# The place of ScalarE's decay in five of sixteen units of a selective-scan kernel

## What was changed

In units 4, 9, 10, 11 and 12 ScalarE's decay of unit j+2 is issued before the drains of that unit (Z0 and Z1 in unit 4; F0 and F1 in 9; F2, F3, T0 and T1 in 10; F4 and F5 in 11; M0 and M1 in 12), and not behind them. In the other units nothing moves. The instructions are the same ones, and those of the other engines are unchanged.

```diff
+                late = (4, 9, 10, 11, 12)
+
                 for j in range(UNITS):
 
+                    if j in late:
+                        decay_of(j + DECAYS)
                     if j == 1 and s.ahead:
                         bank = wait_filled(act, s, "X0")
...
                     if j == 13 and s.front:
                         gates(f, "M", 0, (2,))
 
-                    decay_of(j + DECAYS)
+                    if j not in late:
+                        decay_of(j + DECAYS)
 
                     if j == 3 and s.behind:
                         normalise(c, 1, res, xn2, mixed_done)
```

## What the kernel has to compute

```python
def step(h, inp):                       # over the 324 tokens
    dt_t, B_t, C_t, x_t = inp
    dA = jnp.exp(dt_t[..., None] * A)   # the "decay"
    dBx = (dt_t * x_t)[..., None] * B_t[:, None, :]
    h = dA * h + dBx
    y = jnp.einsum('bdn,bn->bd', h, C_t)
    return (h, y)
...
y = (ys + D_skip * xp) * jax.nn.silu(z)
...
h = h + attn(layernorm(h))
h = h + ffn(layernorm(h))               # 192 -> 768 -> gelu -> 192
```

## Where the time went without the edit

| what | value |
|---|---|
| time, median of 3 | 4306.86 us |
| profiled execution: time, span | 4311.07 us, 4309.3 us |
| VectorE (DVE) busy | 3839.4 us, 89% |
| GpSimd (POOL) busy | 3742.7 us, 87% |
| TensorE (PE) busy | 3703.7 us, 86% |
| ScalarE (ACT) busy | 3336.9 us, 77% |
| idle of VectorE just before its 1024 scans (L1004) | 270.0 us |
| of it, ended by ScalarE's decay (L636) | 146.7 us, 151 times |
| of it, ended by GpSimd's drive (L539) | 122.5 us, 102 times |

### Profiler output for the unedited kernel

The page is one execution under the profiler, slowest core; times in us unless marked ns, Lnnn a source line. Parts: engine busy times, 40 slices in busy tenths (PEclk is TensorE's granted clock), DMA queues, the critical chain, the costliest instruction groups (busy, mean ns, idle before and its releaser), DMA issues.

```text
span 4309.3 us, 67837 instructions
## 1 busy us (share of the span) xinstructions
PE 3703.7 (86%) x18213; PEld 2259.4 (52%) x18213; DVE 3839.4 (89%) x3768; ACT 3336.9 (77%) x6023; POOL 3742.7 (87%) x2786
## 2 busy tenths in 40 slices
PE   2688988888888889889889888888899889888886
PEld 2345555555555555555555555555555555555554
DVE  6699999999999999989989999999989989989985
ACT  1588788788787887887887788887888887887874
POOL 3698898898898899889898899899899888899884
PEclk9699899999999998988988999989988988989987
DMA  2323323323323333333323333332332332333330
GB/s 56 132 94 119 126 95 113 128 96 110 128 98 108 128 102 104 128 102 104 128 99 107 128 100 106 128 103 103 128 110 96 128 108 98 128 102 104 122 104 11
DMA packets 187985, 464.60 MB, mean 108 GB/s; under 512 B 23701, under 2 KB 97236, under 8 KB 187952
## 3 DMA queue, kind: packets, MB, share of 16 engines
q1 hardware_dynamic: 182352, 463.54, 31.9%
q0 software_dynamic: 5600, 0.67, 0.1%
HBM read 388.14 MB, written 82.18 MB: 109 GB/s over the span
## 4 chain that ended last, share of the span: by engine, by line
PE 26%; DVE 22%; issue 19%; POOL 15%; ACT 12%; DMA 5%; DVEq 1%; POOLq 0%; ACTq 0%; SPq 0%
DVE states L1004 14%; PE work L807 13%; POOL big L539 8%; PE y_ps L789 6%; ACT states L636 5%; DMA big<-u_blocks 3%; PE work L865 2%; DVE big L1014 2%; DMA u_blocks<-u 2%; DVE stats L994 2%; POOL corr L590 1%; ACT L740 1%; POOL rstd L524 1%; PE y_ps L788 1%; PE y_ps L829 1%
## 5 line engine op out<-in xcount | busy, mean ns | idle before, releaser
L539 POOL TENSOR_TENSOR big<-big,bcr 128x972 f32<-128x972 f32 x1024 | 2296.1, 2259 | 269.9 <-DMA big<-u_blocks 203.7
L1004 DVE TENSOR_TENSOR_SCAN states<-states,big 128x972 f32<-128x972 f32 x1024 | 2235.2, 2183 | 270.0 <-ACT states L636 146.7
L636 ACT ACTIVATE states<-big,A 128x324 f32<-128x324 f32 x3072 | 1464.0, 524 | 228.3 <-DVE big L1014 217.1
L1014 DVE TENSOR_TENSOR big<-states,bcr 128x972 f32<-128x972 f32 x1024 | 1192.7, 1165 | 80.4
L789 PE MATMUL y_ps<-big,fold 128*32 128x324 f32 x6144 | 915.2, 472 | 213.4 <-DVE big L1014 212.3
L807 PE MATMUL work<-xT,w_in 96*128 96x324 f32 x1536 | 641.3, 567 | 155.3 <-ACT xz L652 153.4
L807 PEld LDWEIGHTS work<-xT,w_in 96*128 96x128 f32 x1536 | 342.1, 237 | 439.7 <-issue 192.7
L789 PEld LDWEIGHTS y_ps<-big,fold 128*32 128x32 f32 x6144 | 182.4, 110 | 669.8 <-DVE big L1014 357.6
L807 PE MATMUL work<-x2T,w 96*128 96x324 f32 x1536 | 471.9, 451 | 13.2 <-ACT gT L658 12.1
L807 PEld LDWEIGHTS work<-x2T,w 96*128 96x128 f32 x1536 | 277.6, 190 | 211.3 <-issue 83.3
L829 PEld LDWEIGHTS y_ps<-w,gT 128*128 128x128 f32 x1536 | 354.7, 252 | 25.9 <-issue 12.3
(11 more groups left out here) (131 smaller groups left out, 4625.1 us busy)
## 6 DMA issues: line engine op xcount, KB each, us to landing
big<-dt_blocks SPq DMA_DIRECT2D x256, 486.0 KB, 8.3
big<-u_blocks SPq DMA_DIRECT2D x256, 486.0 KB, 7.0
bcr<-bc_rows SPq DMA_DIRECT2D x128, 648.0 KB, 5.0
img<-img_dram SPq DMA_DIRECT2D x64, 588.0 KB, 3.7
u_blocks<-u SPq DMA_DIRECT2D x192, 162.0 KB
dt_blocks<-dt SPq DMA_DIRECT2D x192, 161.5 KB
out_dram<-obuf SPq DMA_DIRECT2D x64, 147.0 KB
out_dram<-obuf SPq DMA_DIRECT2D x64, 96.0 KB
```

Source lines behind the costliest of these rows:

```text
L539: nc.gpsimd.tensor_tensor(rows3(dBx[:, r, :]), rows3(u_rep[:, chunk, :]), bcr[:, b.par, 0, q, None, :].broadcast_to([P, ROWS, NTOK]), ALU. ...
L636: last = nc.scalar.activation(states[:, buf, t], dt_rep[:, chunk, t], ACT.Exp, scale=A[:, e, q:q + 1])
L1004: nc.vector.tensor_tensor_scan(states[:, buf, 0:UNIT], states[:, buf, 0:UNIT], dBx[:, j % DRIVES, :], 0.0, ALU.mult, ALU.add).then_inc(sca ...
L1014: nc.vector.tensor_tensor(rows3(prod[:, r, :]), rows3(states[:, buf, 0:UNIT]), bcr[:, b.par, 1, q, None, :].broadcast_to([P, ROWS, NTOK]), ...
```

## Expected

VectorE was taken to bound the loop. Per batch 1.4 us lost at its end less 0.5 us from unit 4 made 0.9 us, 54 us over some 60 batches: 4360 us, shaded to 4355, range 4280 to 4400.

## Measured

The edit hardly moved the run time (+0.33%).

The changed kernel took 4328.65 us (median of 12 runs, 4326.27 to 4332.31) against 4315.84 us for the kernel before on the same chips: ratio 1.0033, 95% interval 1.0021 to 1.0044. It is slower by 0.33%, some 13 us or 0.2 us per batch. The forecast was 4355 us with a range of 4280 to 4400: the direction is right and the time lies in the range, but the loss forecast (54 us, before it was shaded) was four times the measured one.

A forecast was written before the change was run, and what follows sets the result against it.

The forecast's parts named there:

- the loss forecast (54 us, before it was shaded): Whole kernel: 0.9 us lost per batch over some 60 steady batches, 54 us, giving 4360 us, then shaded to 4355.
- Direction, and M2 behind M0's bank: Slower, chance 0.65; in unit 12 M2's matmuls, sharing M0's bank, start about 1.4 us later and take 2.53 us.
- TensorE goes on with the output products, almost no slack, so the MLP's last sum is late: Batch's end: last output group ended at 2464.95, VectorE read it at 2465.11, so the 1.4 us delay reaches VectorE.
- what the batch gives back: Per batch: 0.5 us credited for unit 4, set against the 1.4 us delay from unit 12.
- the delay of 1.4 us reaches VectorE: Batch's end: M2's delay in unit 12 arrives at VectorE whole, counted as 1.4 us per batch.
- Scan 14 gains about 0.7 us: Unit 12: scan 14's decay starts about 0.7 us sooner; the scan had waited 1.40 us for it.
- Unit 4 saves 0.5 us per batch: Unit 4: scan 6 loses its 0.73 us wait, scan 8 most of 0.38 us; GpSimd waits swallow part, 0.5 us credited.
- Units 9 to 11, "nothing there": Units 9 to 11: decays fill ScalarE's waits, drains of F0 to F5 come later, gelu starts at the same time.

## Review

### Why the prediction was wrong in size

The main cause of the loss is unit 12. M0, M1 and M2 are three groups of projection matmuls, M2 writes into the bank that M0 used, and ScalarE's decay of 1.44 us now stands ahead of the drain of M0. So M2's matmuls begin 3.16 us behind the end of gelu and not 1.81 us, and decay 15, which ScalarE runs behind M2's drain, comes too late for its scan. With unit 12 changed alone the kernel took 4329.65 us, ratio 1.0036, as much as the full change (4328.65 us, 1.0033); with units 4 and 12 it took 4327.96 us (1.0022). With unit 12 changed alone but M0 drained ahead of the decay it took 4303.53 us (0.9993): the decay is moved all the same, only M0's bank comes back sooner (M2 again 1.81 us behind gelu), and the cost is gone.

This shows that unit 12 is enough to make the loss, and how. It isn't the only way to it. The full change with unit 12 left out still took 4321.49 us (1.0019), and with M0 drained first 4324.27 us (1.0046), since a second cost, of unit 9, then shows. Only with both gone, unit 9 as before and M0 drained first, was the rest of the change no loss: 4310.78 us (0.9985). That the full change itself pays by way of unit 12 is seen in its trace: 129 us of new waits at scan 15 and the last sum, and matmuls of F as short as before.

Point by point:

- Direction, and M2 behind M0's bank: right. M2's late start and its slow matmuls put decay 15 behind the product of scan 14. Scan 15, which waited for nothing before, waits 1.28 us in most batches, 76.9 us in all.
- "TensorE goes on with the output products, almost no slack, so the MLP's last sum is late": right. That sum waits 52.4 us in all, against 1.3 us before.
- The size, 54 us forecast and 13 us measured: wrong. The term that was mis-sized is what the batch gives back, put at 0.5 us, some 30 us in all. VectorE's waits ahead of scans 6, 8, 11 and 12 fell by 113 us in all. The step that failed is the sentence that the delay of 1.4 us reaches VectorE and is then simply added to the batch. The delay did reach it (129 us of new waits), but the waits of scans 6 to 12 are for ScalarE and GpSimd, which go on with their work while VectorE stands still. A VectorE that comes later finds them done. With unit 12 changed alone, unit 4 being as before, the wait of scan 6 still fell from 35.1 to 2.8 us and that of scan 11 from 45.3 to 15.6 us.
- "Scan 14 gains about 0.7 us": the decay does come sooner. Scan 14 starts 2.78 us behind the end of gelu in the batch shown, against 3.45 us before. But in the full change its wait did not fall (81.9 and 86.4 us), as VectorE reaches it sooner too, with smaller waits ahead of scans 11 and 12. With unit 12 alone it did fall, to 57.0 us.
- Unit 4 saves 0.5 us per batch, 30 us: too much. Changed alone it gave 4303.51 us, ratio 0.9977, 10 us. In its steady batches of 64.8 to 64.9 us the chain of waits runs from the product of scan 3 through TensorE's gate and embedding matmuls to gelu, as before, and decay 6 isn't on it.
- Units 9 to 11, "nothing there": wrong. Changed alone they cost 0.18% (4320.48 us), by a way that stays open, as only two of its batches, both at the ends of the run, take over 66 us. With unit 4 also changed the kernel took 4321.49 us (1.0019) where unit 4 alone gave 0.9977, and here it shows: F0 to F5 are the groups of the MLP's first matmuls, and the decay ahead of F0's drain makes F2 wait for F0's bank. In a batch of 69.6 us that wait was 2.18 us, TensorE's granted clock went from 1.00 to 0.51, and F2 to F5 took 4.69 us a pair where 2.45 us is usual. With M0 drained first, taking unit 9 out moved the ratio from 1.0046 to 0.9985. In the full change this cost hardly shows: F's matmuls take 473.7 us against 471.9 before. Without unit 9 but with unit 12 as changed, the kernel took 4328.92 us (1.0020).

Scan 15's wait needs both the late start and the slow clock. The timeline of the full change has one batch in which M2's four matmuls ran almost at full clock, followed here by the scan:

```profile
977.02 1.43 PE L813 MATMUL work<-xT,w_in 96*128 96x324 f32 x4 [3.14 <-ACT xz L652]
...
980.29 2.19 DVE L1010 TENSOR_TENSOR_SCAN states<-states,big 128x972 f32<-128x972 f32 x1 [0.18 <-ACT states L636]
```

Here scan 15 waited 0.18 us and not 1.28 us, though M2 began as late behind gelu as ever; the last sum still waited 0.52 us. In the kernel before M2 took 2.5 us in 20 of 60 batches, and scan 15 never waited.

The two levels fit what the Trainium skill states in "TensorE: Matmul & The Clock Gate", section "What's actually happening", of a gate that passes either 1.2 or 2.4 GHz. The trace agrees: the granted clock was 1.00 of full speed in a batch where M2's four matmuls took 1.36 us and 0.50 in one where they took 2.53 us.

What stays open: why unit 9's cost keeps away when unit 12 is changed too. In the full change the batches alternate between 65.4 and 64.3 us, and ScalarE waits over 1.8 us for GpSimd's shift, the wait ahead of the slow F groups, in 4 batches, against 22 with unit 12 left out. That VectorE's new waits at the batch's end bring this about is likely, but it was only argued. How much of the time lost by unit 12 would go if M2 always ran at full clock wasn't measured; a kernel that keeps TensorE busy through that wait wasn't run.

### What to carry to other kernels

In a pipeline of engines that wait for each other in a ring, waits at different places of the round can stand in for each other: a new wait at one place shrinks those elsewhere. So don't add a local delay times the number of rounds; find the chain of waits of a steady round and ask by how much the new path exceeds it. When an instruction is moved ahead of a drain, ask first which matmul waits for that very bank: hand the bank back first and put the moved work behind it. Take a set of moves apart one by one, and pairwise, before keeping it: here unit 4 alone saved 0.23%, unit 12 alone cost 0.36%, and a repair that helped one of them by itself didn't help the whole.

### What the runs showed of the hardware that was not expected

A wait on TensorE can cost twice, but its length doesn't tell whether it will. With unit 12 changed alone M2 waited 4.15 us on average for M0's bank, and its four matmuls took 2.53 us in all batches. In the full change M2 waited 3.14 us, and they took 2.4 us or more in 58 of 59 batches. But in the kernel before, 20 batches had a wait of 3.1 us, and in 19 of them the same matmuls took 1.36 us; of its 31 batches with a wait under 2.3 us, 16 took 2.5 us. M2 in one of those fast batches before:

```profile
1806.42 1.36 PE L807 MATMUL work<-xT,w_in 96*128 96x324 f32 x4 [3.11 <-ACT xz L652]
```

The stretch of these matmuls (start and end, length, busy us and instructions of TensorE, its weight loads, VectorE, ScalarE and GpSimd, then TensorE's granted clock, DMA share, GB/s):

```profile
1806.40:1807.70 1.30, 1.28 (x5) 0.95 (x6) 0.00 (x0) 1.30 (x4) 0.21 (x1) 1.00 0.75 299
```

and the stretch of M2 in the batch shown after the change:

```profile
2466.50:2469.00 2.50, 2.50 (x5) 1.69 (x6) 2.40 (x2) 0.27 (x1) 0.00 (x0) 0.50 0.86 282
```

After nearly the same wait the granted clock was 1.00 in one and 0.50 in the other. In the first it was lower only behind M2: 0.70 over the output products, which took 5.74 us there and 4.07 us in a batch with a granted clock of 1.00. The kernel before also pays for a low clock elsewhere: its eight gate matmuls take 4.62 us in the steady batches, where 2.45 us is the time of eight such matmuls at full clock, and those are on the chain that sets the time.
